# Loads of the fc1 weights: 1, 2 and 3 chunks each, in place of two chunks in halves and single ones

## What was changed

The halves of chunks 0 and 1 are gone from the loads. The first load now brings chunk 0 (256 KB, rows of 2 KB), the second chunks 1 and 2 (512 KB, rows of 4 KB), and five more bring three chunks each (768 KB, rows of 6 KB). Chunk 0 is still split and multiplied in two halves; chunk 1 is handled as every later one. The order of fillers is new: two in front of chunk 0, none inside it.

```diff
-HALVED = 2
-W1_LOADS = [1, 1, 2, 3, 3, 3, 3]
+W1_LOADS = [1, 2, 3, 3, 3, 3, 3]
...
 def pieces_through(k):
-    return 2 * HALVED + k - HALVED + 1
+    return 2 + k
...
-            for k in range(HALVED):
-                for h, cols in enumerate(HALVES):
-                    sp.dma_start(w1_raw[:, k, cols], w1_t[:, k, cols]).then_inc(w1_half_in[k][h], 16)
             for i in range(len(W1_LOADS)):
                 load_w1(i)
...
-            def fc1_halved_chunk(k):
-                pe.wait_ge(onehot_ready, k + 1)
+            def fc1_first_chunk():
+                pe.wait_ge(onehot_ready, 1)
                 for h, blocks in enumerate((range(0, M2), range(M2, M1))):
...
-                    if k == 0:
-                        fill(1)
                 last.then_inc(onehot_used, 1)
...
-            fill(1)
-            for k in range(HALVED):
-                fc1_halved_chunk(k)
-            for k in range(HALVED, TAIL_START):
+            fill(2)
+            fc1_first_chunk()
+            for k in range(1, TAIL_START):
                 fc1_chunk(k)
...
-            for k in range(HALVED):
-                for h, cols in enumerate(HALVES):
-                    act.wait_ge(w1_half_in[k][h], 16)
-                    nc.scalar.activation(w1_hi[:, k, cols], w1_raw[:, k, cols],
-                                         ACT.Copy).then_inc(w1_hi_ready, 1)
-            for k in range(HALVED, CHUNKS):
+            act.wait_ge(w1_in[0], 16)
+            for cols in HALVES:
+                nc.scalar.activation(w1_hi[:, 0, cols], w1_raw[:, 0, cols],
+                                     ACT.Copy).then_inc(w1_hi_ready, 1)
+            for k in range(1, CHUNKS):
```

More of the change, by code:

```diff
@@ L30 @@
 TAIL_START = CHUNKS - 3
-HALVED = 2
 HALVES = [slice(0, HD1 // 2), slice(HD1 // 2, HD1)]
-W1_LOADS = [1, 1, 2, 3, 3, 3, 3]
-W1_FIRST = [HALVED + sum(W1_LOADS[:i]) for i in range(len(W1_LOADS))]
-LOAD_OF_CHUNK = [None] * HALVED + [i for i, n in enumerate(W1_LOADS) for _ in range(n)]
+W1_LOADS = [1, 2, 3, 3, 3, 3, 3]
+W1_FIRST = [sum(W1_LOADS[:i]) for i in range(len(W1_LOADS))]
+LOAD_OF_CHUNK = [i for i, n in enumerate(W1_LOADS) for _ in range(n)]
 def pieces_through(k):
-    return 2 * HALVED + k - HALVED + 1
+    return 2 + k
 WARM_UP = 6
 FILL = TB // 2
-assert HALVED + sum(W1_LOADS) == CHUNKS and M1 == 2 * M2 and P == NG * CG
+assert sum(W1_LOADS) == CHUNKS and M1 == 2 * M2 and P == NG * CG
 PARTS = 2
@@ L121, in mlp_kernel @@
         z_spread = sem("z_spread")
-        w1_half_in = [[sem(f"w1_half_in{k}_{h}") for h in range(2)] for k in range(HALVED)]
         w1_in = [sem(f"w1_in{i}") for i in range(len(W1_LOADS))]
@@ L203, in fill @@
                                      start=True, stop=True)
-            def fc1_halved_chunk(k):
-                pe.wait_ge(onehot_ready, k + 1)
+            def fc1_first_chunk():
+                pe.wait_ge(onehot_ready, 1)
                 for h, blocks in enumerate((range(0, M2), range(M2, M1))):
-                    pe.wait_ge(w1_hi_ready, 2 * k + h + 1)
+                    pe.wait_ge(w1_hi_ready, h + 1)
                     for m in blocks:
-                        fc1_product(m, k, w1_hi, k == 0, False)
-                    pe.wait_ge(w1_lo_ready, 2 * k + h + 1)
+                        fc1_product(m, 0, w1_hi, True, False)
+                    pe.wait_ge(w1_lo_ready, h + 1)
                     for m in blocks:
-                        last = fc1_product(m, k, w1_lo, False, False)
-                    if k == 0:
-                        fill(1)
+                        last = fc1_product(m, 0, w1_lo, False, False)
                 last.then_inc(onehot_used, 1)
@@ L407, in _ @@
             dve.wait_ge(cat_step, 2)
[L408 to L412, removed]
+            make_onehot(0)
+            for h, cols in enumerate(HALVES):
+                split_lo(0, cols, w1_in[0], h + 1)
+            for k in range(1, CHUNKS):
                 make_onehot(k)
```

## What the kernel has to compute

```python
oh = jax.nn.one_hot(z, 48).reshape(4096, 48 * 48)
x = relu(bn(oh @ w1.T + b1))          # w1: 512 x 2304
x = relu(bn(x @ w2.T + b2))           # w2: 256 x 512
for i in range(2):
    r = x
    h = relu(bn(x @ rw1[i].T + rb1[i]))
    x = relu(bn(h @ rw2[i].T + rb2[i]) + r)
y = x @ wout.T + bout
```

## Baseline

| | us |
|---|---|
| median of 3 runs | 65.95 (65.82 to 66.14) |
| the profiled execution, its own time | 65.67 |
| span of its slowest core | 63.7 (cores 63.2 to 63.7) |
| PE busy, share of the span | 94% |
| DVE busy, ACT busy | 48%, 42% |

### Profiler output for the unedited kernel

How to read it: one execution, slowest core, us unless ns; L and a number is a source line. 1 busy time by engine, 2 the same in 40 slices (tenths; PEclk the granted TensorE clock), 3 DMA queues, 4 the chain that set the end, 5 groups by cost and what they waited for, 6 DMA issues and landing times.

```text
span 63.5 us, 725 instructions; the slowest of 8 cores (63.2 to 63.7 us)
## 1 busy us (share of the span) xinstructions
PE 59.7 (94%) x260; PEld 46.7 (74%) x260; DVE 30.3 (48%) x60; ACT 26.5 (42%) x49; POOL 1.3 (2%) x7
## 2 busy tenths in 40 slices
PE   5967999999999999999999999999999999999960
PEld 1224788888888888888888888888888888888410
DVE  3339977799999999997800000000000145005500
ACT  5315333718668730001000666050455455664570
POOL 6200000000000000000000000000000000000000
PEclk9999999999999999999999999999999999999999
DMA  0779999999997994000000000000000000000000
GB/s 0 134 192 153 224 257 271 306 352 310 310 364 253 374 374 183 8 0 0 0 0 0 0 0 0 0 0 0 0 10 0 0 0 0 0 0 0 0 0 1
DMA packets 2089, 6.47 MB, mean 102 GB/s; under 512 B 500, under 2 KB 1014, under 8 KB 1958
## 3 DMA queue, kind: packets, MB, share of 16 engines
q1 hardware_dynamic: 2086, 6.43, 34.2%
HBM read 6.43 MB, written 0.00 MB: 101 GB/s over the span
## 4 chain that ended last, share of the span: by engine, by line
PE 89%; DMA 4%; DVE 2%; ACT 1%; issue 1%; DVEq 0%
PE fc_ps L197 52%; PE fc_ps L248 16%; PE even_ps L248 11%; PE odd_ps L248 5%; DMA z_rows<-z_t 4%; PE odd_ps L286 2%; PE fc_ps L286 1%; DVE onehot L355 1%; ACT y_row L343 1%; DVE z_exact L406 1%; PE even_ps L263 1%; PE odd_ps L202 0%; DVEq L351 0%
## 5 line engine op out<-in xcount | busy, mean ns | idle before, releaser
L197 PE MATMUL fc_ps<-onehot,w_hi 128*128 128x512 f32 x72 | 21.5, 396 | 0.4 <-DVE onehot L355 0.4
L197 PE MATMUL fc_ps<-onehot,w_lo 128*128 128x512 f32 x72 | 21.2, 392 | 0.0
L197 PEld LDWEIGHTS fc_ps<-onehot,w_hi 128*128 128x128 f32 x72 | 13.3, 188 | 3.5 <-DVE onehot L355 0.8
L197 PEld LDWEIGHTS fc_ps<-onehot,w_lo 128*128 128x128 f32 x72 | 13.5, 188 | 3.0
L363 DVE TENSOR_TENSOR w_lo<-w_raw,w_hi 128x512 fp32r<-128x512 f32 (+1 forms) x20 | 12.7, 635 | 1.4 <-ACT w_hi L308 1.3
L422 DVE SCALAR_TENSOR_TENSOR presum<-even_ps,bn_scale,x 128x256 f32<-128x256 f32 x4 | 1.8, 484 | 23.2 <-PE even_ps L248 23.2
L308 ACT ACTIVATE w_hi<-w_raw 128x512 fp32r<-128x512 f32 x16 | 9.1, 624 | 6.5 <-DMA w_raw<-w_t 6.5
L355 DVE TENSOR_SCALAR onehot<-even_ps,cats 128x512 fp32r<-128x512 f32 x12 | 9.0, 747 | 0.6 <-PE even_ps L263 0.6
L294 ACT ACTIVATE h<-fc_ps,bn_shift,bn_scale 128x512 f32<-128x512 f32 x4 | 3.1, 782 | 6.9 <-PE fc_ps L197 6.9
L336 ACT ACTIVATE x<-presum,bn_shift 128x256 f32<-128x256 f32 x8 | 3.8, 511 | 4.0 <-DVE presum L422 4.0
L355 DVE TENSOR_SCALAR onehot<-odd_ps,cats 128x512 fp32r<-128x512 f32 x6 | 4.5, 753 | 0.0
(11 more groups left out here) (45 smaller groups left out, 29.4 us busy)
## 6 DMA issues: line engine op xcount, KB each, us to landing
w_raw<-w_t SPq DMA_DIRECT2D x4, 768.0 KB, 12.3
dense_w<-dense_t SPq DMA_DIRECT2D x1, 1536.0 KB, 17.2
w_raw<-w_t SPq DMA_DIRECT2D x4, 128.0 KB, 3.8
w_raw<-w_t SPq DMA_DIRECT2D x2, 256.0 KB, 5.6
w_raw<-w_t SPq DMA_DIRECT2D x1, 512.0 KB, 7.5
z_rows<-z_t SPq DMA_DIRECT2D x1, 96.0 KB, 2.7
vectors<-bn_vectors SPq DMA_DIRECT2D x1, 35.0 KB, 14.4
y<-y_row SPq DMA_DIRECT2D x2, 1.0 KB
```

What stands on the lines that cost most here:

```text
L197: return nc.tensor.matmul(fc1_ps[m][:, :], w[:, k, cols], onehot[:, k % SLOTS, :], start=first, stop=last)
```

## A guess before measuring

The prediction took TensorE's fc1 products to bound the kernel; an earlier end of chunk 0 and start of chunk 1, with later loads in time, summed to 0.2 us gained: 65.75 us, range 65.3 to 66.4.

## On the chip

Slower: a run takes 1.0% more time than it did.

The change made the kernel slower by 1%: ratio 1.0103, 95% interval 1.0071 to 1.0135; medians 66.72 us (66.13 to 67.57, 12 runs) against 65.88 us (65.68 to 66.34, 12 runs). Measured again later beside the kernel before it gave 1.0103 once more (1.0051 to 1.0155).

What follows compares the result with a forecast made beforehand.

Steps and rivals of the forecast that it cites:

- What bounds the kernel: TensorE's fc1 products run with hardly a gap: all 144 need 33.1 us and take 33.9; only their start can move.
- Chunk 0 in one load: Chunk 0's 256 KB land at 5.0 us; TensorE starts at about 5.5 and ends chunk 0 at 7.3 against 7.75 us.
- The landing of chunks 1 and 2: Second load: after 5.0 us its 512 KB, at 280 GB/s, land at 6.9 us.
- The start of chunk 1: After the landing a whole high split takes 0.63 us, so chunk 1 starts at about 7.5 us.
- The sum: All moves at the head of fc1 together: 0.2 us gained, at the edge of what shows.
- The loads behind: Chunks 3 to 5 follow 2.8 us later, at 9.7 us, before their turn at about 11.2.
- The slower way: Load of chunks 1 and 2 lands only at 7.8 us, chunk 1 starts at 8.5, 0.8 late: 66.7 us; slower 0.24.

## Afterwards

### Why the prediction was wrong

The prediction said 65.75 us with 0.2 us gained; the kernel took 66.72 us, and 66.4 was the top of the range. The trace with the change is of its fastest execution, 66.13 us.

- **What bounds the kernel, held.** TensorE's products of fc1 (the first layer, 144 products) were said to set the end, so that the change could only move their start. In the profiled execution chunk 1's first product came 0.45 us later and fc2, the next layer, 0.61 us later.
- **Chunk 0 in one load, held on the slowest core.** Its weights were put at 5.0 us and TensorE's start on them at 5.5; measured 4.94 and 5.50. Chunk 0 was to end at 7.3 us and ended at 7.6 us, still no later than before.
- **The landing of chunks 1 and 2, the step that failed.** The prediction divided the load's 512 KB by the rate of a later stretch, 280 GB/s, and had them at 6.9 us. They landed at 7.1 to 7.5 us on the eight cores, on the slowest at 7.54: 0.524 MB in the 2.6 us after chunk 0, 202 GB/s. The stream moved 235 GB/s between 5.0 and 7.5 us, and when the load was complete 1.17 MB had moved where it and all before it were 0.885 MB. So the rate was lower than taken, and part of it went to the loads behind.
- **The start of chunk 1.** It was forecast at 7.5 us and measured at 8.33: 0.64 us more by the landing, and from landing to product 0.79 us (0.02, 0.64 for ScalarE's split of the weights, 0.14) instead of 0.63. This is the hole: chunk 0 finished, TensorE idle for 0.73 us.
- **The sum.** By the forecast's own terms chunk 1's first product moved from 7.88 to 7.5 us, up to 0.4 us gained, where it wrote 0.2. That is small beside the 0.8 us by which the start was missed.
- **The loads behind, held in effect.** Chunks 3 to 5 were to land at 9.7 us, before their turn; their first split started at 10.50 us, before their turn at about 12.0.
- **The slower way, named with too small a weight.** A landing at 7.8 us with chunk 1 at 8.5 us was given as the way to lose, for 66.7 us. In the execution of 66.13 us the landing was 7.54 us; in one of 66.67 us (six fillers in front of chunk 0, the same loads) it was 8.05 us on the slowest core. So the median of 66.72 us goes with a landing near 8.1 us, an estimate from these two: the mechanism is the one named, the agreement of its 66.7 us with the median is partly luck. Before the change chunk 1 came in two halves. The split of the second began at 6.6 to 7.6 us while the first was already multiplied, and chunk 2 was not needed until 1.8 us later. The joint load took that slack.

The main cause of the measured outcome is that chunk 1 has to wait until chunk 2 has landed as well. In the kernel before, joining only these two loads cost more than the whole change (67.34 us, ratio 1.0178). In the changed kernel, with six filler products in front of chunk 0 to keep TensorE busy, giving chunks 1 and 2 a load each took it from 66.75 us (ratio 1.0117) to 66.21 us (1.0037). There chunk 2's split started at 7.94 us in the median of the cores, where the joint load's was 7.90, and chunk 1's at 6.57. With two fillers the same edit left half of the executions with a late core (65.3 us of span or more) and the median of all at 66.92 us; only the other half was faster (1.0017). The fillers are not the cause of the 1%: with six instead of two in front of chunk 0 the changed kernel stayed at 1.0117.

A second cost came with chunk 0 as one load and was not forecast. Until it lands TensorE idles, and on some cores it then ran its first products at half rate: three of eight with chunk 0 whole as the only edit, after idle stretches of 0.45 to 1.36 us that began before the clock had risen, and two of eight in one execution of the changed kernel, after stretches of 1.76 and 2.08 us that began after it. With chunk 0 whole as the only edit the kernel took 67.86 us (1.0242), and 66.42 us (1.0059) once six fillers covered the idle time. Of 17 executions of the changed kernel five had a core at 65.3 us of span or more. One of these five has a trace (68.28 us), and it shows the half rate on its two late cores; a second (68.48 us) has the same mean granted clock of 0.974 on its slowest core. For the other three the cause isn't shown, as a late landing alone took cores to 65.4 us when only chunks 1 and 2 were joined. The 1% doesn't need this cost: it is there in the executions without such a core.

What stays open: why the joint load's split starts at 7.2 to 7.6 us in one execution and at 7.3 to 8.5 us in another; and the rest of 0.4% with chunk 1 alone and six fillers, which goes with chunk 0 starting at 6.21 us on the slowest core but wasn't taken apart. Chunk 0 whole keeps 0.6% with six fillers, so part of that rest may be chunk 0's own load or the fillers.

### What to carry to other kernels

A load's consumer waits for all of it, so at the head of a pipeline where the stream is barely ahead, join a chunk only with chunks whose landing it can afford to wait for: two loads of 256 KB beat one of 512 KB here by 0.8% (66.21 against 66.75 us), with the last byte of the two landing at about the same time. Price such a load by when a trace shows loads of that place complete, not by its bytes over the rate of a later stretch. And look at the slowest core of many executions: where TensorE idles in front of the first real product, try fillers until the data is there. Here they took executions with a core at 65.3 us of span or more from 15 of 32 to none of 21, at a remainder of 0.4 to 0.6% over the kernel before.

### What the runs showed of the hardware

- Cores whose TensorE clock had not risen when an idle stretch began often stayed at the lower level after it. With chunk 0 in one load as the only edit to the kernel before, three cores at the lower level idled for 0.45, 1.03 and 1.36 us, stayed there through all of chunk 0 and started fc2 at 40.77, 41.99 and 42.78 us; the five others, risen before chunk 0, at 38.88 to 39.59. Not every such stretch goes with it: with chunk 1 split in halves one core at the lower level idled for 0.80 us and then ran chunk 0 at the upper one, and in a later execution of the changed kernel (68.28 us) one did so after 0.63 us.
- A core that had risen can fall back: in that same execution two did, within the first products after idle stretches of 1.76 and 2.08 us. Others kept the upper level, after 1.42 us in front of chunk 0 (chunk 0 whole) and after 1.88 us between chunks 0 and 1 (chunks 1 and 2 joined).
- The granted clock shows the fall and not the late rise. On the core that fell after 1.76 us it reads 0.50 from 7 to 10 us. This window of the slowest core with chunk 0 whole as the only edit reads 1.00, while its products of 512 columns are 0.43 us apart:

```profile
8.00:10.00 2.00, 2.00 (x7) 1.23 (x5) 1.73 (x4) 0.83 (x2) 0.00 (x0) 1.00 1.00 325
```

- The same landing varies a lot between cores: with a load of 256 KB for chunk 1 alone, its split started at 5.55 to 7.56 us on the eight cores of one execution.
